# Banded attention with a ternary linear layer: projections over 512-row blocks, 128-row output tiles, and most transposes as DMAs

### What is the reference?

```python
xn = layernorm(x)                       # x: (2, 16384, 1024) float32, no scale or shift
q, k, v = xn @ w_q + b_q, xn @ w_k + b_k, xn @ w_v + b_v       # 16 heads of 64
# position i attends to positions i-3 .. i+3 of its own sequence
scores = einsum("bhsd,bhskd->bhsk", q, k[window]) / sqrt(64)   # outside the sequence: -inf
attn = softmax(scores)
a = einsum("bhsk,bhskd->bhsd", attn, v[window]) @ w_o + b_o
s = max(mean(abs(w_f)), 1e-5)           # one number for the whole matrix
w_t = clip(round(w_f / s), -1, 1) * s
out = x + a + xn @ w_t.T
```

### Which lines change?

The rows are now held in three rings of columns, each with 128 repeated at its end so that a window never wraps: 12 tiles of 128 normalised rows, and 1024 columns each of queries and keys. An input tile is loaded, normalised and turned once, 33 in all. Queries and keys are projected in eight blocks of 512 columns; six keys that are left over have a small job of their own (`k_rest`). Values and attention stay on 34 windows of 122 queries; attention's result goes into a ring of 512 columns, evicted by VectorE where ScalarE did it. Both output projections run on 32 tiles of 128 rows, so two of the 34 steps of the loop have none. The softmax weights and input tiles 9 to 32 are transposed by DMAs that the SyncE queue issues (`to_keys`, `to_columns`); input tiles 0 to 8 still go through TensorE. All five weight matrices are laid out anew on the host in column blocks, and a job waits for its own blocks of 1 MB alone. The projections' PSUM ring has three banks where it had two, values are made two windows ahead, and the value bias goes in at attention's eviction where a product of its own stood before the loop (`bias_row`). The ternary matrix holds -1, 0 and 1, and its scale is applied at the end.

```diff
+NT = 32
+NX = 33
+ROWS = 128 * NX
+PT = 9
+RX = 1536
+RK = 1024
+RA = 512
+PX, PK = RX + 128, RK + 128
...
+        def weight_load(n, d):
+            q.dma("gpsimd", f"{n}{d}", lambda e: e.dma_start(
+                w_b[n][:, 2048 * d:2048 * d + 2048], w_h[n][128 * d:128 * d + 128, :]), (n, d))
...
+        def pe_columns(j):
+            bank = p_f[:, 512 * (j % 2):512 * (j % 2) + 512].bitcast(BF16)
+            q.need("tensor", ("xn", j), "idm")
+            if j >= 2:
...
                 q.do("tensor", lambda e, c=c: e.transpose(
...
-        t_last = []
-
+                    bank[:, 128 * c:128 * c + 128], xn[j % 2][:, 128 * c:128 * c + 128], idm[:, :]),
+                    ("xt", j) if c == 7 else None)
+
+        def pe_copy(j):
+            bank = p_f[:, 512 * (j % 2):512 * (j % 2) + 512].bitcast(BF16)
+            q.need("vector", ("xt", j))
+            q.do("vector", lambda e: e.tensor_copy(
+                xnt3[:, :, 128 * j:128 * j + 128],
+                bank.rearrange("p (c n) -> p c n", c=8, n=128)), ("xc", j))
+
+        def to_columns(j):
+            q.need("sync", ("xn", j))
+            if j >= 12:
+                i = j - 12
+                q.need("sync", ("f", i), ("v", min((128 * i + 127) // TQ, NW - 1)), ("qk", i // 4))
+            elif j >= 9:
+                q.need("sync", ("tern", 3), ("tern", 4))
+            col = 128 * (j % 12)
+            q.dma("sync", f"t{j % 2}", lambda e: e.dma_start_transpose(
+                xnt3[:, :, col:col + 128], xn[j % 2][:, :]), ("xt", j))
+            if j >= 12 and j % 12 == 0:
+                q.dma("sync", "tm", lambda e: e.dma_start_transpose(
+                    xnt3[:, :, RX:RX + 128], xn[j % 2][:, :]), ("xm", j))
+                q.point[("xt", j)] = q.point[("xm", j)]
+                q.point[("xs", j)] = (f"t{j % 2}", q.count[f"t{j % 2}"])
...
-            return n, p_p[:, 512 * (n % 2):512 * (n % 2) + 512]
+            if n >= 3:
+                q.need("tensor", ("pev", n - 3))
+            return n, p_p[:, 512 * (n % 3):512 * (n % 3) + 512]
+
...
+        def ring_copy(eng, dst3, c, b, f, key):
+
+            at = 512 * b % RK
+            if at == 0 and b:
+                q.do(eng, lambda e: f(e, dst3[:, c, RK:RK + 128], slice(0, 128)))
+            q.do(eng, lambda e: f(e, dst3[:, c, at:at + 512], slice(0, 512)), key)
...
         def q_job(b, c):
             n, bank = next_bank()
-            nw = nwin(b)
-            q.need("tensor", ("w", "wq"), *[("xnt", BW * b + w) for w in range(nw)])
+            q.need("tensor", ("wq", c // 2))
+            for j in range(4 * b, 4 * b + 5):
+                tile_ready("tensor", j)
+            lo = 512 * b % RX + 3
             for k in range(8):
                 q.do("tensor", lambda e, k=k: e.matmul(
-                    bank[:, 0:TQ * nw],
-                    w_b["wq"][:, k * H + 128 * c:k * H + 128 * c + 128],
-                    block_cols(b, k)[:, 0:nw, 3:3 + TQ],
-                    start=(k == 0), stop=(k == 7)), ("pj", n) if k == 7 else None)
+                    bank, wide("wq", 256)[:, c // 2, k, 128 * (c % 2):128 * (c % 2) + 128],
+                    xnt3[:, k, lo:lo + 512], start=(k == 0), stop=(k == 7)),
+                    ("pj", n) if k == 7 else None)
             q.need("scalar", ("pj", n), "bq8")
...
-            nw = nwin(b)
-            q.need("tensor", ("w", "wk"), *[("xnt", BW * b + w) for w in range(nw)])
+            q.need("tensor", ("wk", c // 2))
+            for j in range(4 * b, 4 * b + 4):
+                tile_ready("tensor", j)
+            lo = 512 * b % RX
             for k in range(8):
                 q.do("tensor", lambda e, k=k: e.matmul(
-                    bank[:, 0:KW * nw],
-                    w_b["wk"][:, k * H + 128 * c:k * H + 128 * c + 128],
-                    block_cols(b, k)[:, 0:nw, :],
...
+        def k_rest():
+
+            n, bank = next_bank()
+            tile_ready("tensor", 32)
+            for c in range(8):
+                for k in range(8):
+                    q.do("tensor", lambda e, c=c, k=k: e.matmul(
+                        bank[:, 8 * c:8 * c + 6], wide("wk", 256)[:, c // 2, k, 128 * (c % 2):128 * (c % 2) + 128],
+                        xnt3[:, k, 4096 % RX:4096 % RX + 6], start=(k == 0), stop=(k == 7)),
+                        ("pj", n) if c == 7 and k == 7 else None)
...
-        def e_transpose(i, hf):
-            q.need("tensor", ("en", i, hf), "idm")
-            if t_last:
-                q.need("tensor", t_last[-1])
-            for h in range(8):
...
+        def to_keys(i, hf):
+            q.need("sync", ("en", i, hf))
+            q.need("sync", ("av", i - 1, hf) if i >= 1 else ("tern", 7))
+            q.dma("sync", f"e{hf}", lambda e: e.dma_start_transpose(et[hf], en[hf][:, :]), ("et", i, hf))
...
+                    q.do("tensor", lambda e, c=c, par=par: e.matmul(
+                        p_a[64 * par:64 * par + 64, TQ * c:TQ * c + TQ],
+                        v_sb[i % NV][:, 512 * hf + 128 * c + 64 * par:512 * hf + 128 * c + 64 * par + 64],
...
-            q.need("scalar", ("av", i, hf))
-            if i >= 2:
-                q.need("scalar", ("o", i - 2))
-            q.do("scalar", lambda e: e.copy(
-                att[i % 2][:, 4 * TQ * hf:4 * TQ * hf + 4 * TQ], p_a[:, 0:4 * TQ]), ("att", i, hf))
-
-        def f_proj(i):
-            b, w = divmod(i, BW)
+            q.need("vector", ("av", i, hf), "bvs")
+            lo, n = TQ * i % RA, min(TQ, OWN - TQ * i)
+            free = (TQ * i + n - 1) // 128 - RA // 128
+            if free >= 0:
+                q.need("vector", ("o", free))
+            else:
+                q.need("vector", ("tern", 5), ("tern", 6))
+            src = p_a[:, 0:4 * TQ].rearrange("p (c n) -> p c n", c=4, n=TQ)
+            cuts = [(0, min(n, RA - lo))] + ([(RA - lo, n)] if lo + n > RA else [])
+            for a, z in cuts:
+                at = (lo + a) % RA
+                q.do("vector", lambda e, a=a, z=z, at=at: e.scalar_tensor_tensor(
+                    att3[:, 4 * hf:4 * hf + 4, at:at + z - a], src[:, :, a:z], wab[:, 10:11],
+                    bvs[:, 4 * hf:4 * hf + 4][:, :, None].broadcast_to([128, 4, z - a]),
+                    ALU.mult, ALU.add), ("att", i, hf))
+
...
+            lo = 128 * t % RX + 3
...
-                        p_f[0:TQ, 512 * jh:512 * jh + 512], xw(b, k, w, 3, 3 + TQ),
-                        w_b["wft"][:, k * H + 512 * jh:k * H + 512 * jh + 512],
-                        start=(k == 0), stop=False), ("f", i) if (k == 7 and jh == 1) else None)
...
+                        p_f[:, 512 * jh:512 * jh + 512], xnt3[:, k, lo:lo + 128],
+                        wide("wft", 512)[:, jh, k, :],
+                        start=(k == 0), stop=False), ("f", t) if (k == 7 and jh == 1) else None)
...
+        def o_proj(t):
+            i, lo = last_window(t), 128 * t % RA
...
+        def xr_load(t):
+            if t >= NT:
+                return
+            if t >= NR:
+                q.need("sync", ("st", t - NR))
...
+        def store(t):
+            q.need("sync", ("out", t))
+            q.dma("sync", f"o{t % NR}", lambda e: e.dma_start(
+                out_h[128 * t:128 * t + 128, :], xr[t % NR][:, :]), ("st", t))
...
+        def wf_tern(k):
+            q.need("vector", "wthr")
             q.do("vector", lambda e: e.tensor_scalar(
-                dn[:, :], wf32[k], wab[:, 11:12], wab[:, 9:10], ALU.is_lt, ALU.mult), ("wdn", k))
+                wf_part(k), wf32[k], wab[:, 12:13], None, ALU.is_lt), ("wdn", k))
             q.need("vector", ("wdn", k))
-            q.do("vector", lambda e: e.tensor_tensor(up, up, dn[:, :], ALU.subtract), ("tern", j))
-            q.point["wft"] = q.point[("tern", j)]
...
+        def first(j):
+            stats(j)
+            normalise(j, "scalar")
+            if j < PT:
+                pe_columns(j)
+                pe_copy(j)
+            else:
+                to_columns(j)
...
                 scores(n, 0)
                 mask_max(n, 0)
...
+            if s + 2 < NW:
+                v_job(s + 2, 0)
+                v_job(s + 2, 1)
+            if n < NW:
                 exps(n, 0)
...
+                scores(n, 1)
+            if not qk:
+                if n < NW:
+                    add_mask(n, 1)
+                att_v(s, 0)
+                att_evict(s, 0)
+                if n < NW:
+                    row_max(n, 1)
+            elif n < NW:
+                mask_max(n, 1)
+            for b, c in qk[:1]:
+                q_job(b, c)
+                k_job(b, c)
+            if qk:
+                att_v(s, 0)
+                att_evict(s, 0)
             if n < NW:
...
                 weights(n, 0)
...
+                to_keys(n, 0)
+                exps(n, 1, range(4))
+            for b, c in qk[1:]:
+                q_job(b, c)
+                k_job(b, c)
             if n < NW:
...
                 exps(n, 1, range(4, 8))
...
+            if t is not None:
```

(175 more changed lines are left out.)

488 lines of the change are left out of this document (179 added, 309 removed).

### Where does the old version spend its time?

How to read it: one execution, slowest core, us unless ns; L and a number is a source line. 1 busy time by engine, 2 the same in 40 slices (tenths; PEclk the granted TensorE clock), 3 DMA queues, 4 the chain that set the end, 5 groups by cost and what they waited for, 6 DMA issues and landing times.

```text
span 809.1 us, 13208 instructions; the slowest of 8 cores (792.4 to 809.1 us)
## 1 busy us (share of the span) xinstructions
PE 729.5 (90%) x4706; PEld 397.9 (49%) x4706; DVE 488.6 (60%) x616; ACT 386.5 (48%) x1415; POOL 92.2 (11%) x54
## 2 busy tenths in 40 slices
PE   0497686999999999999999999999999999999997
PEld 0253233555545555555555555555555555566654
DVE  2433569667555666666666666666666655566673
ACT  1264214554543445555555555544444454465452
POOL 3002003111100111111111111100121111111100
PEclk9999886888888999999999999999999999999999
DMA  8989604222121122222221222222211111111211
GB/s 190 217 222 215 104 1 156 79 77 91 66 77 43 60 78 78 77 78 78 77 76 64 70 77 77 78 78 78 75 53 53 51 51 52 51 52 52 70 32 40
DMA packets 20913, 66.63 MB, mean 82 GB/s; under 512 B 2672, under 2 KB 2800, under 8 KB 20848
## 3 DMA queue, kind: packets, MB, share of 16 engines
q1 hardware_dynamic: 16496, 57.40, 21.9%
q0 software_dynamic: 4352, 8.39, 6.6%
HBM read 57.39 MB, written 16.78 MB: 92 GB/s over the span
## 4 chain that ended last, share of the span: by engine, by line
PE 45%; ACT 20%; DVE 19%; issue 8%; DMA 6%; SPq 1%; DVEq 0%; POOL 0%; ACTq 0%; POOLq 0%
ACT sm L338 13%; PE p_p L237 11%; PE p_p L255 9%; PE p_p L281 7%; PE p_f L407 7%; PE p_f L396 6%; DVE sm L323 4%; DVE bst L172 3%; DVE nmx L330 3%; DVE xr L429 3%; DMA x<-x 3%; ACT xnt L216 2%; DMA wst<-wft 2%; DVE en L349 2%; PE p_t L358 2%
## 5 line engine op out<-in xcount | busy, mean ns | idle before, releaser
L338 ACT ACTIVATE sm<-sm,nmx 122x128 f32<-122x128 f32 x544 | 211.4, 393 | 33.3 <-DVE nmx L330 28.6
L237 PE MATMUL p_p<-xnt,wq_b 128*128 128x488 bf16 (+1 forms) x576 | 131.9, 375 | 29.7 <-ACT qt L245 28.5
L423 POOL TENSOR_TENSOR xr<-xr,brow 122x1024 f32<-122x1024 f32 (+1 forms) x34 | 80.4, 2367 | 612.1 <-DMA xr<-x 612.1
L264 DVE TENSOR_SCALAR kt<-p_p,bias_sb 128x512 bf16<-128x512 f32 (+1 forms) x72 | 51.9, 720 | 140.1 <-PE p_p L255 140.1
L255 PE MATMUL p_p<-xnt,wk_b 128*128 128x512 bf16 (+1 forms) x576 | 131.3, 373 | 0.0
L281 PE MATMUL p_p<-wv_b,xnt 128*128 128x512 bf16 x544 | 130.1, 395 | 0.0
L396 PE MATMUL p_f<-wft_b,xnt 128*122 128x512 bf16 x544 | 129.8, 394 | 0.2 <-DVE xr L429 0.2
L407 PE MATMUL p_f<-wo_b,att 128*122 128x512 bf16 x544 | 127.6, 389 | 0.0
L338 ACT ACTIVATION_READ_ACCUMULATOR sm<-sm,nmx 122x1 f32 x544 | 104.2, 192 | 0.0
L237 PEld LDWEIGHTS p_p<-xnt,wq_b 128*128 128x128 bf16 x576 | 55.5, 100 | 89.4 <-issue 40.1
L245 ACT ACTIVATE qt<-p_p,bq 128x488 bf16<-128x488 f32 (+1 forms) x72 | 46.0, 638 | 103.3 <-PE p_p L237 103.3
(11 more groups left out here) (55 smaller groups left out, 439.5 us busy)
## 6 DMA issues: line engine op xcount, KB each, us to landing
x<-x SPq DMA_DIRECT2D x34, 512.0 KB, 4.0
xr<-x SPq DMA_DIRECT2D x34, 512.0 KB, 4.5
out<-xr SPq DMA_DIRECT2D x33, 448.0 KB
wq_b<-wq POOLq DMA_DIRECT2D x4, 512.0 KB, 17.3
wk_b<-wk POOLq DMA_DIRECT2D x4, 512.0 KB, 31.7
xr<-wft SPq DMA_DIRECT2D x4, 512.0 KB, 9.7
wv_b<-wv POOLq DMA_DIRECT2D x4, 512.0 KB, 15.0
wo_b<-wo POOLq DMA_DIRECT2D x4, 512.0 KB, 25.2
```

What stands on the lines that cost most here:

```text
L237: q.do("tensor", lambda e, k=k: e.matmul(bank[:, 0:TQ * nw], w_b["wq"][:, k * H + 128 * c:k * H + 128 * c + 128], block_cols(b, k)[:, 0:nw ...
L264: q.do("vector", lambda e: e.tensor_scalar(kt[b % 2][:, c * BW * KW:c * BW * KW + KW * nw], bank[:, 0:KW * nw], bias[:, 8 + c:9 + c], None ...
L338: q.do("scalar", lambda e, h=h: e.activation(sm[hf][0:TQ, KW * h:KW * h + KW], sm[hf][0:TQ, KW * h:KW * h + KW], AF.Exp, bias=nmx[hf][0:TQ ...
L423: q.do("gpsimd", lambda e: e.tensor_tensor(xr[i % NR][0:n, :], xr[i % NR][0:n, :], brow[0:n, :], ALU.add), ("xrb", i))
```

### How fast was the old version?

| What | Value |
|---|---|
| The profiled execution's own time (span), slowest core | 809.1 us; all cores 792.4 to 809.1 us |
| TensorE busy (PE) | 729.5 us, 90% |
| VectorE busy (DVE) | 488.6 us, 60% |
| ScalarE busy (ACT) | 386.5 us, 48% |
| GpSimd busy (POOL) | 92.2 us, 11% |
| DMA traffic | 66.63 MB, mean 82 GB/s |
| Weight rows of the softmax on VectorE: add mask, row maximum, multiply | 1219, 1220, 1251 ns, 68 of each |
| Exponentials on ScalarE | 393 ns and 192 ns for its accumulator read, 544 of each |
| VectorE's copy of the transposed weights, `et<-p_t` | 68 of 661 ns, 44.9 us |
| An input load of 512 KB | 4.0 us from issue to landing |
| DMA traffic by fortieths of the span, the first five | 190, 217, 222, 215, 104 GB/s |

### What was expected?

The prediction took TensorE to bound the kernel: 100 us of start + 568 of TensorE work in the loop + 50 idle + 4 for the last store = 722 us, 8 in 10 between 695 and 765.

### What happened to the run time?

Change in run time: -10.9%.

The changed kernel takes 0.8906 of the time of the kernel before (95% interval 0.8878 to 0.8934): 722 and 724 us where the kernel before took 811 to 816 us. That is the forecast of 722 us. In some executions of either kernel the cores of one die show a lower granted clock and take longer (four of the changed kernel's six, the profiled one among them: 0.938 on cores 0 to 3 against 0.978), so times are of the other executions, and rows are of core 5 where nothing else is said. It took 795.3 us before and 713.4 us after.

What follows compares the result with a forecast made beforehand.

Steps and rivals of the forecast that it cites:

- TensorE bounds the loop, so work taken off it comes back one for one: Main loop, 679 us with 649.6 us of TensorE work: work taken off TensorE should shorten it nearly one for one.
- TensorE keeps 638 us, 91 less than before: Whole kernel: TensorE's 729.5 us of busy time falls by 91 us, bias product of about 4 us counted, to 638 us.
- The forecast's base of 729.5 us: Whole kernel before: TensorE busy for 729.5 of 809.1 us, the figure from which removed work was subtracted.
- The other terms: TensorE work removed besides softmax weights' transposes: input transposes 17 us, output projections 15 us, queries and keys 13 us.
- The loop starts near 100 us: Ahead of the loop: input and weights take about 50 us, then second blocks and four value jobs 35 us.
- 50 us of idle time in the loop: Main loop: 50 us of TensorE idle time against 29 before, for steps without a query and key job.
- A transpose by DMA has most of a step to land: Loop's DMA transposes: each has some 19 us to land; 94 at a plain load's 4 us would fill 376 us.
- The feared queue behind slow transposes, 850 us: SyncE queue: transposes over 9 us each, two per step, 34 x 22 + 100 = 850 us; slower by over 2%: 0.06.

### Why was the prediction right, and where its steps were not?

The time came out as forecast, 722 us; the reason given held for the kernel after and not for the kernel before, and errors in the sum cancelled twice: the start and the idle time were off by about 25 us each, and TensorE's work had a base 20 us too high and 27 us too much taken off. So the number was in good part luck. The forecast added 100 us of start, 568 of TensorE's work in the loop, 50 of idle time and 4 for a store; core 5 shows 125.2, 563.2 and 24.6 us, and 713.4 in all.

**TensorE bounds the loop, so work taken off it comes back one for one.** For the kernel before this was wrong, and it is the step that failed. With the softmax weights' transposes (41.8 us of TensorE) and their copies (44.9 us of VectorE) replaced there by plain DMA copies, the time was 1.0003 of the kernel before. A busy share of 90% does not say that the engine sets the step: the old step was a cycle of output sum, layer norm statistics, root, query eviction, query and key job, scores, maximum and 16 exponentials, 21.3 us round in most steps and 21.4 us in the kernel without transposes. The chain that ended last had said it, with 45% TensorE, 20% ScalarE and 19% VectorE. The prediction read the busy shares and not this line. The Trainium skill, Perfetto Trace Analysis, Identifying the Most-Contended Engine, says that matmul busy time is no good measure of how close a kernel is to its limit, because pipelined instructions look smaller in a trace. The ratio of 1.0003 gives another reason not to lean on it. The same section calls the engine with the highest occupancy the most contended and says to optimise it first, with TensorE's headroom judged by its weight loads' busy share (49% here) or its share of peak FLOPs. Of the busy shares TensorE's was the highest, 90%, and taking 544 transposes off it bought nothing; the measurement decides.

**Main cause of the 11%.** Two things together, and the larger is worth its time only after the smaller. The new order cuts the cycle: the layer norm's statistics come behind the ternary projection, values are made two windows ahead, and the third bank lets TensorE run on. Then TensorE's work sets the step and what left it pays nearly in full. In times, against 802 us, with plain DMA copies in place of the DMA transposes: new order, blocks, tiles and start with every transpose still on TensorE and two banks, 779.4 us (-23); the softmax weights and input tiles 9 to 32 off TensorE as well, 731.3 us (-48; on core 5 -41.5, for 44.5 us less of busy time); the third bank, 717.5 to 720.5 us (-11 to -14). Values two windows ahead were not tried by themselves. That cutting the cycle is worth something by itself was shown in the kernel before: with only the layer norm moved to later in the step it took 781.1 us (0.9744), and TensorE's part of the chain rose from 45% to 77%. With the transposes off TensorE as well it took 767.8 us, so 13 us of what had been zero. How much of the 23 us is the order and how much the 17 us less of TensorE's busy time (core 5, 709.1 to 692.3 us) was not separated. In the old order the transposes paid no more than 13 us; by the trace a second cycle, 20.05 us round through the exponentials, the root, attention's eviction, the output projection and the query and key jobs, stood behind the first, and the chain was 48% TensorE again. Putting attention's evictions on VectorE moved the wait and left 769.5 us; which link would cut this cycle was not found.

**TensorE keeps 638 us, 91 less than before.** It kept 644.7 us on core 5, but from 709.1 before, so only 64.4 us left it. The forecast's base of 729.5 us was of the slowest core, at a granted clock of 0.952 where core 5 had 0.982. And rows by shape overlap each other: on core 5 those of the kernel before add up to 758 us and TensorE was busy for 709.1. So a row that goes takes less than its figure off the total. The weights' transposes had a row of 41.8 us; taking them off took 24 us off TensorE's busy time in the kernel before and 27.5 with the layer norm later, and 544 added ones that nobody reads brought 31 us. That last run cost 22 to 25 us, so in the new order the work counts even without VectorE's share. The other terms were too large as well, by the rows of core 5: 10.1 us for the output projections and not 15, 9.2 for queries and keys and not 13, 13.9 for the input transposes and not 17.

**The loop starts near 100 us.** It started at 125.2, no sooner than before (125.9). The forecast took the DMA phase to end at 50 us, from 2.5 MB of input and 8 MB of weights at 217 GB/s, and then 35 us of work; it left out what tiles 5 to 8 cost on the way and that the ternary matrix is fetched at the same time: GpSimd issues the loads of the query and key weights and of seven of the ternary matrix's eight parts between 13 and 25 us. In 20 to 60 us the DMA engines are busy throughout and an input load takes 15.4 us to land, where it took 8.0 in the same stretch of the kernel before:

```profile
x<-x SPq DMA_DIRECT2D x5, 512.0 KB, 15.4
```

But slow loads are not what the engines waited for: from 20 to 83 us neither VectorE nor TensorE has a wait that ends with a DMA. TensorE idles 19.1 us there ahead of the transposes of tiles 5 to 8, each time until ScalarE has normalised the tile, and its granted clock is 0.81 to 0.86. The first scores start at 83.3 us, and from there to the loop it is 41.9 us and not 35. With the four tiles' work moved behind the key jobs the time stayed at 717.4 us (0.8929), and the trace shows the waits moved between the query jobs (15.5 us) and a lower clock, 0.67 from 60 to 82.5 us. What would shorten the start was not found; that the order of these queues holds it is read from the traces and not shown by a run.

**50 us of idle time in the loop.** It was 24.6 us on core 5. The fear was for steps without a query and key job, where VectorE has as much to do as TensorE; in such steps, from 640 to 700 us, TensorE was busy for 57.0 of the 60 us with VectorE at 50.1, and the wait for the query eviction, 21.3 us before, is gone with the third bank (with two it is 9.8 us). Against the 25 us missing in the start this helped to make the sum right.

**A transpose by DMA has most of a step to land.** Right: 3.1 us, never waited for by TensorE in the loop, and plain copies in their place gave 0.895 to 0.898 against 0.8906. The feared queue behind slow transposes, 850 us, had nothing in it. The Trainium skill, Advanced Engine Details and Errata, X-Bar Transpose (TRN2), says that such DMAs are as fast as regular ones. Here a tile of softmax weights, 128 by 1024 bf16, took 3.1 us transposed and 2.3 us copied, so a third longer, while an input tile took 3.2 us either way, and it did not matter.

### What carries over to other kernels?

Ahead of taking work off the busiest engine, read its share of the chain that ended last in one step of the loop: if that is far under its busy share (45% against 90% here), look for a cycle through other engines that sets the step; here the work came off for nothing until a link of it was cut. The link was an eviction queued behind something unrelated on an in-order engine, and moving the unrelated thing to later in the step was a few lines (2.6% with no work removed). Then read the chain again, since a second cycle can stand just behind the first (steps of 21.3 us, then 20.4, and 20.1 with the transposes gone). Size work to be removed by the engine's total busy time and not by a row that overlaps others (24 to 31 us here against 41.8), and on one core at one clock. And check a sum by its stages once the result is known: a total that fits can be two errors.

### What was not expected of the hardware?

VectorE's multiply of the softmax weights has a median of 1225 ns in the kernel before and 1226 ns in the changed one, but its mean went from 1240 to 1561 ns and its longest from 1616 to 3357. All 20 of more than 1.4 us run into a GpSimd addition of the bias row, as these rows of the changed kernel's timeline show (core 5; start us, us):

```profile
408.64 3.24 DVE L393 TENSOR_TENSOR en<-sm,rec 128x1024 bf16<-128x1024 f32 x1 [0.17 <-DVE rec L389]
414.31 1.23 DVE L393 TENSOR_TENSOR en<-sm,rec 128x1024 bf16<-128x1024 f32 x1 [0.17 <-DVE rec L389]
...
408.45 2.35 POOL L470 TENSOR_TENSOR xr<-xr,brow 128x1024 f32<-128x1024 f32 x1 [15.30 <-DMA xr<-x]
```

GpSimd began 0.19 us earlier and ended at 410.80; the multiply ended 1.08 us after that, about one multiply. Where the multiply begins first, it is the addition that is long (3.40 us at 311.21, with a multiply of 1.23 us from 311.17). The Trainium skill, SBUF — State Buffer, SBUF: two separate sides, describes a port pair shared by VectorE and GpSimd that the first holds for its whole instruction if VectorE reads two inputs from SBUF; these rows agree, with the one that began later taking about its own time after the other's end. Plain DMA copies in place of the transposes leave the mean as high (1606 ns), so it is not the transposes. It costs VectorE some 22 us over the span (68 times the difference of the means); how much of that reaches the end was not tried.
